# Attention in two phases: keys and values for all sequences first, then units of four heads by 256 rows, with scores of 64 channels per matmul

**Profiler page.** One profiled execution on the slowest core, in us unless ns is written; L12 is line 12 of the kernel. 1 busy time (PEld: TensorE's weight loads), 2 busy tenths in 40 slices (PEclk: granted clock), 3 DMA queues, 4 the chain that ended last, 5 costly groups with the idle time before them and its releaser, 6 DMA issues. The chain is left out here.

```text
span 2665.4 us, 60791 instructions
## 1 busy us (share of the span) xinstructions
PE 2418.4 (91%) x18124; PEld 2197.3 (82%) x18125; DVE 1942.1 (73%) x5342; ACT 1349.4 (51%) x2881; POOL 1274.9 (48%) x1444
## 2 busy tenths in 40 slices
PE   7999999999968999999999999999992999999866
PEld 5777777777757999999999999999992899999833
DVE  7988888888854666666666666666672778877768
ACT  5555565655544544444444444444441566665523
POOL 4676667676642222233222332223321677876656
PEclk9999999999979999999999999999996999999955
DMA  3011111111011111211111111111107677776578
GB/s 133 29 36 35 31 30 32 35 35 35 28 38 63 56 49 55 67 66 53 57 54 66 66 48 63 54 66 66 45 33 287 227 242 252 246 253 221 185 246 272
DMA packets 170802, 263.44 MB, mean 99 GB/s; under 512 B 33560, under 2 KB 123296, under 8 KB 170720
## 3 DMA queue, kind: packets, MB, share of 16 engines
q1 hardware_dynamic: 156672, 225.70, 26.1%
q0 software_dynamic: 12960, 35.67, 3.7%
q10 hardware_dynamic: 1088, 1.07, 0.1%
HBM read 180.79 MB, written 81.59 MB: 98 GB/s over the span
## 5 line engine op out<-in xcount | busy, mean ns | idle before, releaser
L1290 ACT ACTIVATE b_qT<-b_ps_qk,b_bq_c 128x256 f32<-128x256 f32 x256 | 121.6, 475 | 397.8 <-PE b_ps_qk L1134 397.8
L1371 DVE TENSOR_REDUCE b_mx<-b_ps_s 128x4 f32<-128x308 f32 x256 | 121.6, 475 | 204.9 <-PE b_ps_s L1167 110.1
L1189 PE MATMUL b_ps_o<-b_vv,b_pT 77*128 77x65 f32 x2048 | 259.5, 269 | 0.8 <-DVE b_o_n L1391 0.8
L1189 PEld LDWEIGHTS b_ps_o<-b_vv,b_pT 77*128 77x128 f32 x2048 | 248.7, 192 | 6.2 <-issue 5.4
L570 DVE SCALAR_TENSOR_TENSOR a_conv<-a_xc_pad,a_cw,a_conv 128x256 f32<-128x256 f32 x384 | 236.1, 674 | 9.4 <-ACT a_conv L457 9.4
L1301 ACT ACTIVATE b_pe_<-b_sd 128x308 f32<-128x308 f32 x256 | 118.0, 461 | 217.9 <-DVE b_sd L1375 215.1
L1589 POOL TENSOR_TENSOR b_ve<-b_mv,b_ln_eps 128x1 f32<-128x1 f32 x64 | 12.2, 191 | 412.9 <-DVE b_mv L1414 412.9
L1977 POOL DMA_INDIRECT made_scratch<-c_o_s,c_to x142 | 150.2, 1058 | 90.7 <-issue 48.5
L112 PE MATMUL c_ps_h<-c_xT_hi,c_w 128*128 128x256 f32 x568 | 169.0, 298 | 23.6 <-DMA c_b_c<-in_c_b 14.6
L1167 PE MATMUL b_ps_s<-b_kz,b_qT 128*128 128x154 f32 x1024 | 188.3, 306 | 0.0
L112 PE MATMUL c_ps_o<-c_w,c_h_hi 128*128 x568 | 161.4, 284 | 20.1 <-DMA c_w<-parts_scratch 16.5
(11 more groups left out here) (266 smaller groups left out, 8563.7 us busy)
## 6 DMA issues: line engine op xcount, KB each, us to landing
c_w<-parts_scratch SPq DMA_DIRECT2D x79, 1024.0 KB, 16.3
c_xa<-sent_scratch SPq DMA_DIRECT2D x71, 260.0 KB, 2.7
parts_scratch<-b_w_cut SPq DMA_DIRECT2D x32, 512.0 KB, 4.6
d_got<-made_scratch SPq DMA_DIRECT2D x32, 512.0 KB, 5.4
a_xT_f<-in_xT SPq DMA_DIRECT2D x32, 256.0 KB, 3.1
a_x_f<-in_x SPq DMA_DIRECT2D x32, 256.0 KB, 2.6
x_scratch<-a_x_t SPq DMA_DIRECT2D x32, 256.0 KB, 2.2
b_xa<-x_scratch SPq DMA_DIRECT2D x32, 256.0 KB, 2.9
```

Of the source, the lines that this page charges most:

```text
L1189: last = pe.matmul(ps_o[:, (HD + 1) * i:(HD + 1) * i + HD + 1], pT[:, u.par, i, :], vv[:, b.par, G * g + i, :], start=True, stop=True)
L1290: act.activation(qT[:, b.par, m, :], ps_qk[:, 0:L], ACT.Identity, bias=bq_c[:, m:m + 1])
L1371: dve.tensor_reduce(mx[:, u.par, :], s, AX.X, ALU.max).then_inc(s_mx, 1)
```

**Starting point.**

| what | value |
|---|---|
| time, median of 3 runs | 2664.46 us (2661.05 to 2668.21) |
| profiled execution, time | 2667.21 us |
| profiled execution, span | 2665.4 us |
| TensorE busy | 2418.4 us (91%) |
| VectorE busy | 1942.1 us (73%) |
| ScalarE busy | 1349.4 us (51%) |
| GpSimd busy | 1274.9 us (48%) |
| mean transfer rate | 99 GB/s |

**Task.**

```python
H, D = 16, 64
q = (Q @ Wq.T + bq).reshape(n, lq, H, D)        # lq = 256 rows
k = (K @ Wk.T + bk).reshape(n, lk, H, D)        # lk = 77 rows, K = V = context
v = (V @ Wv.T + bv).reshape(n, lk, H, D)
scores = jnp.einsum('nqhd,nkhd->nqkh', q, k) / jnp.sqrt(jnp.float32(D))
attn = jax.nn.softmax(scores, axis=2)
out = jnp.einsum('nqkh,nkhd->nqhd', attn, v).reshape(n, lq, H * D)
return out @ Wo.T + bo
```

**Modification.** A new phase between mixer and attention computes the keys of four sequences per matmul and the values of 128 context rows per matmul, and stores them to memory; it also cuts and stores all 32 parts of the experts' weights. The attention phase then loads keys and values per sequence and has four units per sequence, each of four heads by 256 rows. Each head's scores are a matmul of 64 channels, on the lower or the upper half of the partitions. Exponentials are taken out of the scores' PSUM banks, one activation per head and 128 rows with the maximum as bias. Probabilities are divided by their sum before the transpose, and attend gives its result already transposed. The second-layer weights of the experts and their rows are loaded during attention.

```diff
-    PER = 8
+    PER = 4
...
+def keys_values_phase(nc, n_seq, signals, done_with, ctxT, weights, proj, w2, routing, keys, values):
...
+    GROUP = 4
+    N = GROUP * LK
+    SUBS = 2
+    ROWS = SUBS * N
+    CHUNKS = n_seq // (GROUP * SUBS)
+    TILES = [(r, min(P, ROWS - r)) for r in range(0, ROWS, P)]
+    PARTS = 4 * E
...
+            def load_part(i):
+                if i >= 2:
+                    sp.wait_ge(s_cut_lo, i - 1)
+                sp.dma_start(w_raw[:, i % 2, :], routing.w_parts[i, :, :]).then_inc(s_raw[i % 2], 16)
+
+            def store_part(i):
+                sp.wait_ge(s_cut_lo, i + 1)
...
+            for ch in range(CHUNKS):
+                for sub in range(SUBS):
+                    next_part()
+                    next_part()
+                    store_keys(ch * SUBS + sub)
+                if ch + 2 < CHUNKS:
+                    load_c(ch + 2)
+                for t in range(len(TILES)):
+                    next_part()
+                    store_values(ch, t)
...
+            for ch in range(CHUNKS):
+                par = ch % 2
+                pe.wait_ge(s_chi, ch + 1)
+                pe.wait_ge(s_clo, ch + 1)
+                for sub in range(SUBS):
+                    for m in range(MH):
+                        i = (ch * SUBS + sub) * MH + m
...
+                        if i >= 4:
+                            pe.wait_ge(s_kc, i - 3)
+                        for k in range(KD):
+                            last = split3(pe, ps_k[i % 4][:, 0:N],
+                                          (wk_hi[:, k, P * m:P * m + P], wk_lo[:, k, P * m:P * m + P]),
+                                          (c_hi[:, par, k, N * sub:N * sub + N], c_lo[:, par, k, N * sub:N * sub + N]),
+                                          k == 0, k == KD - 1)
+                        last.then_inc(s_k, 1)
+                for t, (r, n) in enumerate(TILES):
+                    for half in range(2):
+                        i = (ch * len(TILES) + t) * 2 + half
...
+                        for k in range(KD):
+                            last = split3(pe, ps_v[i % 4][0:n, :], (c_hi[:, par, k, r:r + n], c_lo[:, par, k, r:r + n]),
+                                          (wv_hi[:, k, 512 * half:512 * half + 512],
+                                           wv_lo[:, k, 512 * half:512 * half + 512]), k == 0, k == KD - 1)
+                        last.then_inc(s_v, 1)
...
+        @block.gpsimd
+        def _(pool):
+            done_with.clear(pool)
+            for i in range(PARTS):
+                pool.wait_ge(s_raw[i % 2], 16 * (i // 2 + 1))
+                if i >= 2:
+                    pool.wait_ge(s_cut_out[i % 2], 16 * (i // 2))
+                pool.tensor_copy(w_cut[:, i % 2, 0, :], w_raw[:, i % 2, :]).then_inc(s_cut_hi, 1)
+                pool.wait_ge(s_cut_hi, i + 1)
+                pool.tensor_tensor(w_cut[:, i % 2, 1, :], w_raw[:, i % 2, :], w_cut[:, i % 2, 0, :].bitcast(F32),
+                                   ALU.subtract).then_inc(s_cut_lo, 1)
...
-        ps_s = [ctx.enter_context(nc.psum_tensor(f"b_ps_s{i}", [P, 512], F32)) for i in range(2)]
-        ps_qk = ctx.enter_context(nc.psum_tensor("b_ps_qk", [P, 512], F32))
-        ps_x = ctx.enter_context(nc.psum_tensor("b_ps_x", [P, 512], F32))
-        ps_pT = ctx.enter_context(nc.psum_tensor("b_ps_pT", [P, 512], F32))
-        ps_o = ctx.enter_context(nc.psum_tensor("b_ps_o", [P, 512], F32))
+        ps_s = ctx.enter_context(nc.psum_tensor("b_ps_s", [P, GM, 512], F32))
+        ps_pT = ctx.enter_context(nc.psum_tensor("b_ps_pT", [P, GM, 512], F32))
+        ps_q = ctx.enter_context(nc.psum_tensor("b_ps_q", [P, 512], F32))
...
+            def load_keys(b):
+                if not b.before(2):
+                    sp.wait_ge(s_s, b.ago(2).count(4, 4))
+                for a in range(2):
+                    half = slice(HD * a, HD * a + HD)
+                    sp.dma_start(kz[half, b.par, a, :, :].rearrange("p m k -> p (m k)"),
+                                 keys[bass.ds(b.value(), 1), half, :].rearrange("o p n -> (o p) n")
+                                 ).then_inc(s_kz_in[b.par], 16)
+
+            def load_values(b):
+                if not b.before(2):
+                    sp.wait_ge(s_oT, b.ago(2).count(4, 4))
+                sp.dma_start(vv[:, b.par, :], values[bass.ds(b.value() * LK, LK), :]).then_inc(s_vv_in[b.par], 16)
+
+            def load_later(b):
+
+                if b.known() and b.value() < E:
+                    e = b.value()
+                    sp.dma_start(w2[:, e, :, :, :].rearrange("p q h n -> p q (h n)").bitcast(F32),
+                                 routing.parts[4 * e + 2:4 * e + 4, :, :].rearrange("q p n -> p q n")).then_inc(s_ahead, 16)
+                    sp.dma_start(weights.rows[:, e, :, :], rows_in[e, 0:2, :].partition_broadcast(P)).then_inc(s_ahead, 16)
...
             def scores(u):
-                b, j, g = u.item, u.v // 4, u.v % 4
-                pe.wait_ge(s_qkc, b.count(8, 8))
-                if not u.before(2):
-                    pe.wait_ge(s_sd, u.ago(2).count(1, 1))
+                b, g = u.item, u.v
+                if g == 0:
+                    pe.wait_ge(s_kz_in[b.par], b.half * 32 + 32)
+                pe.wait_ge(s_qc, u.count(1, 1))
+                if not u.before(1):
+                    pe.wait_ge(s_exp, u.ago(1).count(1, 1))
                 for i in range(GM):
-                    last = pe.matmul(ps_s[u.par][:, 2 * LK * i:2 * LK * i + 2 * LK],
-                                     qT[:, b.par, GM * g + i, P * j:P * j + P],
-                                     kz[:, b.par, GM * g + i, :, :].rearrange("p a k -> p (a k)"),
-                                     start=True, stop=True)
+                    for j in range(NT):
+                        for a in range(2):
+                            half = slice(HD * a, HD * a + HD)
+                            last = pe.matmul(s_scores[:, a, NT * i + j, :], qT[half, u.par, i, P * j:P * j + P],
+                                             kz[half, b.par, a, GM * g + i, :], start=True, stop=True)
                 last.then_inc(s_s, 1)
 
             def turn_p(u):
-                pe.wait_ge(s_exp, u.count(1, 1))
+                pe.wait_ge(s_pn, u.count(1, 1))
                 if not u.before(1):
-                    prev = u.ago(1)
-                    pe.wait_ge(s_pTc[prev.par], half_count(prev))
-                for i in range(G):
-                    last = pe.transpose(ps_pT[0:LK, P * i:P * i + P], pe_[:, u.par, i, :], ident)
+                    pe.wait_ge(s_pTc, u.ago(1).count(1, 1))
+                for i in range(GM):
+                    for j in range(NT):
+                        for a in range(2):
+                            at = L * a + P * j
+                            last = pe.transpose(ps_pT[0:LK, i, at:at + P], pn[:, u.par, C // 2 * a + NT * i + j, :], ident)
                 last.then_inc(s_pT, 1)
...
             def attend(u):
-                b, g = u.item, u.v % 4
-                pe.wait_ge(s_pTc[u.par], half_count(u))
-                pe.wait_ge(s_vc, b.count(2, 2))
-                if not u.before(1):
-                    pe.wait_ge(s_on, u.ago(1).count(1, 1))
-                for i in range(G):
-                    last = pe.matmul(ps_o[:, (HD + 1) * i:(HD + 1) * i + HD + 1], pT[:, u.par, i, :],
-                                     vv[:, b.par, G * g + i, :], start=True, stop=True)
-                last.then_inc(s_o, 1)
-
-            def turn_o(u):
-                pe.wait_ge(s_on, u.count(1, 1))
+                b, g = u.item, u.v
+                if g == 0:
+                    pe.wait_ge(s_vv_in[b.par], b.half * 16 + 16)
+                pe.wait_ge(s_pTc, u.count(1, 1))
                 if not u.before(1):
                     pe.wait_ge(s_olo, u.ago(1).count(1, 1))
-                flat = o_n[:, u.par, :, :].rearrange("p g d -> p (g d)")
                 for i in range(GM):
-                    last = pe.transpose(ps_oT[:, P * i:P * i + P], flat[:, P * i:P * i + P], ident)
+                    for a in range(2):
+                        at = HD * (G * g + 2 * i + a)
+                        last = pe.matmul(ps_oT[HD * a:HD * a + HD, L * i:L * i + L], vv[:, b.par, at:at + HD],
+                                         pT[:, u.par, i, L * a:L * a + L], start=True, stop=True)
                 last.then_inc(s_oT, 1)
...
             run_steps(pe, n_seq, by_unit(
-                [(queries_keys, 0, 1), (scores, 0, 2), (turn_p, 1, 2), (attend, 2, 2), (turn_o, 3, 2), (project, 4, 2)],
-                {0: [(values(0), 1)], 1: [(turn_x2(0), 3)], 2: [(rank, 4)], 3: [(values(1), 1)], 4: [(gate(0), 3)],
-                 5: [(turn_x, 0)], 6: [(turn_x2(1), 3)], 7: [(gate(1), 3)]}), peel=8)
+                [(queries, 0, 1), (scores, 1, 1), (turn_p, 3, 1), (attend, 4, 1), (project, 5, 1)], {},
+                {0: [(rank, 4)], 1: [(turn_x, 0)], 2: [(turn_x2, 3)], 3: [(gate, 3)]}), peel=8)
...
```

(184 more changed lines are left out.)

474 lines of the change are left out of this document (218 added, 256 removed).

**Forecast.** A serial chain of 7.1 us was taken to bound each attention unit: attention 934 + 157 = 1091 us instead of 1205. With 30 us from second-layer weights, 2664 - 114 - 30 = 2520 us, range 2430 to 2640.

**Outcome.** Change in run time: -5.6%.

The kernel takes 2516.8 us (2510.47 to 2518.38, 4 runs) against 2666.3 us of before (2661.05 to 2670.03, 4 runs): ratio 0.9436, 95% interval 0.9412 to 0.946. The profiled execution has a span of 2513.9 us against 2665.4 us, 151.5 us less.

The account below looks back on a forecast made before the run.

Parts of the forecast that it names:

- TensorE's work that goes: Attention units: keys, values and the transposes of the outputs leave, about 8.5 us of TensorE per sequence, by estimate.
- Limit of a unit after: Attention units: scores, transposes, attend, copy and exponentials in series give 6.3 to 8.2 us; 7.1 taken, 28.4 per sequence.
- Attend: Attention units: 64 short records, about 0.12 us apart, become 32 of 256 columns, much the same time if run singly.
- Scores: Attention units: records double from 32 to 64, 4 us more at 0.14 us apart, nothing if matmuls on two halves overlap.
- New phase: Keys and values phase before attention: moves about 48 MB at 305 GB/s, so about 157 us, longer than its matmuls.
- Second-layer weights: Start of the experts: weights load during attention; 30 of the 52 us TensorE idles between 1990 and 2100 us return.
- The sum: Whole kernel: 2664 - 114 - 30 = 2520 us, from attention with its new phase and the second-layer weights.
- The attention after: Attention without the new phase: 32 sequences of 28.4 us and 25 us for the ends make 934 us.
- the attention before: Attention stage of the kernel before: about 800 to 2005 us, taken as 1205 us.

**Why the prediction was right, and which of its terms were not.**

The time was right: 2520 us were predicted and 2516.8 us measured. Its terms were off by more, in both directions, and one of its mechanisms was wrong. (A unit is four heads by 256 rows, four to a sequence. A record is one matmul in the trace; a matmul in 32 bits leaves two.)

**Main cause, shown.** TensorE bounds the units of the attention, before by the trace (busy 589 of 600 us) and after by runs that added work to it or took work away, and the change takes work off it. The largest part is the keys and values: with that work put back into the units (and the new phase kept) the kernel took 2717.9 us instead of 2516.8, 201 us more. The attention's own part fell from 1210.7 to 901.5 us, 309 us. The remaining 108 us, 3.4 us per sequence, answer in the trace to the transposes of the outputs that are gone (1.8 us per sequence) and to attend with half as many records of more columns (6.7 to 4.1 us). These make 4.4 us; about 1 us of it is lost again to longer transposes of the exponentials (3.7 to 4.1 us) and to gaps, among them 0.21 us ahead of each unit's scores. This second part is read from traces and was not taken apart by a run. The new phase costs 172 us of the 309, so 137 us are left. The experts phase is 16.8 us shorter on top of that, since it no longer waits for its second-layer weights.

**TensorE's work that goes: right.** The prediction took 8.5 us per sequence off TensorE for keys, values and the transposes of the outputs. The 201 us for keys and values are 6.3 us per sequence, and with 1.8 us for the transposes they are 8.1 us.

**Limit of a unit after: wrong step.** The prediction let a chain in series (scores, transposes, attend, copy, exponentials) set 7.1 us per unit. A unit took 6.94 us, but TensorE's own stream set it, with one wait per sequence (19.5 us of 500), which ends as VectorE empties a PSUM bank. With two thirds of the query matmuls left out, which lie outside that chain, the kernel took 2423.4 us, 93 us less, where the chain would have kept it at 2517 us. Only then, at 6.25 us per unit, did the steady part show TensorE waiting for the exponentials (26.7 us in 500 us). The chain was too long by the exponentials above all: it took 6.17 us in the trace, and of the difference to 7.1 us they are 0.7. Eight were put at 2.5 us from the 0.316 us of a single short activation; they took 1.83 us, as they start 0.21 us apart, though the profile gives 348 ns for each.

**Attend: wrong.** The prediction took 32 records of 256 columns to need much the same time as the 64 short ones of before, unless they overlap. They take 4.1 us per sequence instead of 6.7 us (before, the records start 0.105 us apart; the prediction took 0.12 us). With its matmuls issued two on one half of the columns and then two on the other, instead of alternating, the kernel took 2509.4 us (ratio 0.9406, 0.9356 to 0.9457, against 0.9436), so overlap of neighbours on different halves isn't what made it short: eight records that stream 256 columns took 1.02 us, eight of before that streamed 65 took 0.84 us.

**Scores: right for the matmuls.** The prediction let twice as many score records cost nothing if those on the two halves of the rows overlap: they took 4.2 us per sequence against 4.1. With the scores issued four on one half and then four on the other the kernel took 2556.8 us, with each score matmul over all 128 rows 2564.9 us. So scores of 64 channels gained nothing on TensorE against before; they avoided a loss of 40 to 48 us that smaller score matmuls would have brought. They have a cost that the prediction does not name: a gap of 0.21 us ahead of each unit's scores, absent with full rows. That is 27 us over 128 units, as an estimate from the two traces. No run put the score matmuls of before, one for a pair of heads, into the new units. The Trainium skill, in TensorEngine Tiling (Array Packing), section Tiling Modes, says that different tiles can load weights and multiply in parallel. For halves of the rows the runs agree (a unit's scores took 1.05 us alternating and 1.56 us in two groups); for attend's halves of the columns no run here shows such an overlap.

**New phase: longer than its matmuls, right; size off.** It was put at 157 us from 48 MB at 305 GB/s. It moved that at a mean of 279 GB/s and took 172 us. With a third of its matmuls it still took 166 us, so TensorE does not set it. That the rate of the transfers does is not shown: the queue of loads and stores also waited 84.4 us for GpSimd's cut of the weights.

**Second-layer weights: size off.** Of 52 us that TensorE idles around the start of the experts, the prediction took 30 back; 16.8 us came. The stretch between the last projection and the first expert matmul did not shrink (33.6 and 33.9 us). What went is one wait of 16.5 us for these weights, behind the first-layer matmuls.

**The sum.** The attention after was put at 934 us and took 901.5, 32 us less, and the attention before was put at 1205 us and took 1210.7, 6 us more: both made the forecast too slow. Against them stand 15 us too little for the phase and 13 us too much for the weights. That the total came within 4 us is in part luck, as these terms cancel.

**What to carry to other kernels.**

Work that an engine at 98% does for small pieces is worth moving into a phase of its own where it can be done in large ones, but the phase has its own bound: here it took back 172 of 309 us, and TensorE did not set its length. Before a chain of waits is taken as the limit, compare it with the sum of the busiest engine's stream, and measure by removing work of that engine that lies outside the chain. In this kernel, scores split into halves of the rows took no more time in all only with neighbours on different halves, and even then a gap of 0.21 us per unit stood ahead of them.

**What was not expected of the hardware.**

A score matmul in 32 bits stands in the trace as two records. One record took 0.112 us over 128 rows, 0.098 us over 64 rows on the same half as its neighbours and 0.066 us with alternating halves, all of 77 columns. From the last load of the queries, which run over all rows, to the first load of the scores passed 0.33 us with scores of 64 rows and 0.12 us with scores of 128.

Around attend, whose output covers half of the columns, weight loads stood idle for no reason that the profile shows, ahead of attend and ahead of the projection behind it; this is a view of the waits of the kernel after from 1200 to 1700 us (total, times, longest):

```profile
PEld b_ps_out L112 <- issue: 27.7, 72, 0.4
...
PEld b_ps_oT L1381 <- issue: 11.6, 72, 0.2
```

That is 0.55 us per unit; the waits of the loads of before show no such row for the projection. By the timeline the matmuls in front still run meanwhile, those of attend until 1507.90 us where the next load starts at 1507.83, so how much of it is lost time is not shown. The Trainium skill, in TensorEngine Tiling (Array Packing), section Tiling Modes, says that changing the tiling mode drains TensorE. These rows agree with it, and so does the gap ahead of the scores, which fell from 0.33 to 0.12 us when these ran over all rows; no run here took the change of mode away for attend.
